# Experts streamed by slots, a ring of fifteen units, six parts, thirty tiles split, normalising moved to ScalarE

**Trace summary.** How to read it: one execution, slowest core, us unless ns; L and a number is a source line. 1 busy time by engine, 2 the same in 40 slices (tenths; PEclk the granted TensorE clock), 3 DMA queues, 4 the chain that set the end, 5 groups by cost and what they waited for, 6 DMA issues and landing times.

```text
span 336.4 us, 6704 instructions
## 1 busy us (share of the span) xinstructions
PE 320.3 (95%) x1749; PEld 254.3 (76%) x1749; DVE 284.4 (85%) x778; ACT 229.4 (68%) x561; POOL 94.4 (28%) x130
## 2 busy tenths in 40 slices
PE   6967999899999999999999999999999999999895
PEld 6955434586786886886886877864599999999795
DVE  3998987979989889899899898875869999999366
ACT  1697795498695875976976976916767777777500
POOL 3000000022832031032031222311188666665000
PEclk9999999999999999999999999999999999999999
DMA  6999988699999999999999999996050000000024
GB/s 198 368 410 417 350 317 267 203 381 411 338 399 383 355 361 399 385 392 340 391 407 355 394 385 358 405 428 262 0 190 1 2 0 0 0 0 0 1 95 156
DMA packets 23541, 88.32 MB, mean 263 GB/s; under 512 B 3040, under 2 KB 3936, under 8 KB 21984
## 3 DMA queue, kind: packets, MB, share of 16 engines
q1 hardware_dynamic: 22400, 84.41, 66.4%
q0 software_dynamic: 1120, 3.67, 2.8%
HBM read 84.40 MB, written 3.67 MB: 262 GB/s over the span
## 4 chain that ended last, share of the span: by engine, by line
PE 84%; DVE 7%; ACT 5%; issue 1%; POOL 1%; DVEq 0%; POOLq 0%; ACTq 0%
PE banks L1306 12%; PE banks L1308 12%; PE banks L1307 12%; PE banks L1364 11%; PE banks L1372 10%; PE banks L1281 7%; PE banks L1290 7%; PE banks L1334 4%; PE banks L1403 4%; PE banks L1220 2%; DVE adj_lo L995 1%; ACT sq L520 1%; ACT adj_hi L573 1%; PE banks L1266 1%; DVE sc L694 1%
## 5 line engine op out<-in xcount | busy, mean ns | idle before, releaser
L995 DVE TENSOR_TENSOR adj_lo<-raw,adj_hi 128x1024 fp32r<-128x1024 f32 x98 | 116.6, 1227 | 11.8 <-ACT adj_hi L573 8.9
L573 ACT ACTIVATE adj_hi<-raw 128x1024 fp32r<-128x1024 f32 x98 | 102.5, 1068 | 24.0 <-PE banks L1308 14.7
L1306 PE MATMUL banks<-adj_hi,xt_hi 128*128 128x512 f32 x196 | 80.9, 413 | 1.9 <-DVE adj_lo L995 1.9
L1308 PE MATMUL banks<-adj_hi,xt_lo 128*128 128x512 f32 x196 | 76.7, 391 | 0.0
L1307 PE MATMUL banks<-adj_lo,xt_hi 128*128 128x512 f32 x196 | 76.5, 390 | 0.0
L1121 DVE TENSOR_TENSOR f_w<-weff,ws 128x1028 f32<-128x1028 f32 (+1 forms) x41 | 49.6, 1211 | 5.8 <-POOL f_h L501 2.6
L501 POOL COPY f_h<-h 128x128 f32 x80 | 46.6, 614 | 24.1 <-PE banks L1364 17.7
L1306 PEld LDWEIGHTS banks<-adj_hi,xt_hi 128*128 128x128 f32 x196 | 36.8, 188 | 13.0 <-issue 4.6
L1307 PEld LDWEIGHTS banks<-adj_lo,xt_hi 128*128 128x128 f32 x196 | 36.9, 188 | 8.3 <-issue 1.4
L1308 PEld LDWEIGHTS banks<-adj_hi,xt_lo 128*128 128x128 f32 x196 | 36.8, 188 | 8.2
L1364 PE MATMUL banks<-f_h,f_w 128*128 128x128 f32 x320 | 42.2, 275 | 0.3 <-issue 0.3
(11 more groups left out here) (210 smaller groups left out, 371.0 us busy)
## 6 DMA issues: line engine op xcount, KB each, us to landing
raw<-adj_t SPq DMA_DIRECT2D x112, 512.0 KB, 5.8
weff<-wr_t SPq DMA_DIRECT2D x4, 2056.0 KB, 16.3
raw<-adj_t SPq DMA_DIRECT2D x8, 1024.0 KB, 7.3
xm<-x SPq DMA_DIRECT2D x4, 512.0 KB, 6.5
xt_in<-x_t SPq DMA_DIRECT2D x4, 512.0 KB, 8.2
xr<-x_rows POOLq DMA_DIRECT2D x8, 256.0 KB, 4.9
x_dram<-xr POOLq DMA_DIRECT2D x6, 256.0 KB, 4.1
xm<-x_dram SPq DMA_DIRECT2D x1, 1536.0 KB, 6.6
```

The source lines that it names most:

```text
L573: nc.scalar.activation(adj_hi[:, part_of(par, h), :], unit[h % RING], ACT.Copy).then_inc(hi_made, 1)
L995: V.tensor_tensor(adj_lo[:, at, :], unit[h % RING], adj_hi[:, at, :].bitcast(F32), ALU.subtract).then_inc(lo_made, 1)
L1306: T.matmul(bank[par][:, :], xt_hi[:, t, :], hi, start=(t == 0), stop=False)
L1308: mm = T.matmul(bank[par][:, :], xt_lo[:, t, :], hi, start=False, stop=False)
```

**Timings so far.**

- time, median of 3: 337.79 us
- the profiled execution: 337.88 us, span 336.4 us
- TensorE busy: 320.3 us (95%)
- VectorE busy: 284.4 us (85%)
- ScalarE busy: 229.4 us (68%)
- GpSimd busy: 94.4 us (28%)
- moved by DMA: 88.32 MB, 263 GB/s over the span
- chain that ended last: PE 84%, DVE 7%, ACT 5%

**Reference program.**

```python
def gnn(x, adj, weight, bias):                  # x is 4096 x 128, adj is 4096 x 4096
    h = proj(mobius_matvec(weight, x, 1.0), 1.0)
    h = proj(mobius_add(h, proj(expmap0(bias[None, :], 1.0), 1.0), 1.0), 1.0)
    support_t = adj @ logmap0(h, 1.0)
    h = proj(expmap0(support_t, 1.0), 1.0)
    return proj(expmap0(relu(logmap0(h, 1.0)), 1.0), 1.0)

def ffn(x, route_id, Wi, bi, Wr, br, Ws, bs, Wo, bo):
    route = repeat(route_id, 64)                # one expert for each 64 tokens
    h = relu(x @ Wi.T + bi)                     # 128 -> 256
    for l in range(2):
        shared = h @ Ws[l, 0].T + bs[l, 0]
        routed = h @ Wr[l, route].T + br[l, route]
        h = relu(shared + routed + h)
    return h @ Wo.T + bo                        # 256 -> 128

x = x + gnn(layernorm(x), adj, ...)
x = x + ffn(layernorm(x), ...)
```

**Modification.** Thirty tiles of each block are split rather than 28, so two stay native; the halves of `adj_hi` and `adj_lo` stand in six parts rather than four. The ring takes fifteen units, a whole block but for its native tiles. The room for it was that of all experts' weights: these are no longer kept in SBUF, and SyncE loads the weights of each slot's expert (526 KB) when the slot comes, into a ring of four. The normalising of block b-2 leaves VectorE for ScalarE, as an activation with scale and bias; VectorE makes the negated mean for it and GpSimd the product. The pieces of row work stand at later chunks.

```diff
-PART = 4
+PART = 6
-SPLIT = CHUNKS - 1
-HALVES = SPLIT * SUBS
-RING = HALVES // 2
+HALVES = CHUNKS * SUBS - 1
+SPLIT_TILES = HALVES * SK
+RING = HALVES
...
-ACT_SUPPORT_AT, ACT_SQUARES_AT, ACT_RELU_SQUARES_AT, ACT_FINAL_AT, ACT_TANH_AT = 1, 2, 3, 4, 6
+ACT_SUPPORT_AT, ACT_SQUARES_AT, ACT_NORMALISE_AT, ACT_RELU_SQUARES_AT, ACT_FINAL_AT, ACT_TANH_AT = 2, 3, 3, 4, 5, 7
...
-DVE_NORMALISE_AT, DVE_MAX_AT, DVE_GAINS_AT, DVE_X2_AT = 2, 4, 5, 6
-PE_ROWS_AT, PE_TURN_AT = 0, 2
-SLOTS_AT, TABLES_AT = 21, 25
+DVE_MAX_AT, DVE_GAINS_AT, DVE_X2_AT = 5, 6, 7
+PE_ROWS_AT, PE_TURN_AT = 0, 4
+SLOTS_AT, TABLES_AT = 20, 22
...
-        weff = sb("weff", [P, LAYERS * KH, E1, HB])
...
+        f_r = [sb(f"f_r{n}", [P, LAYERS * KH * HB]) for n in range(4)]
...
             def load_block(b, par):
+                if isinstance(b, int) and b == 0:
+                    return
                 for h in range(HALVES):
-                    if isinstance(b, int) and b == 0 and h < RING:
-                        continue
-                    if isinstance(b, int) and b * HALVES + h - RING < HALVES:
-                        sp.wait_ge(first_used, b * HALVES + h - RING + 1)
+                    if isinstance(b, int) and b == 1:
+                        sp.wait_ge(first_used, h + 1)
                     else:
-                        sp.wait_ge(lo_made, (b - 1) * HALVES + h - RING + 1)
-                    sp.dma_start(unit[h % RING], adj_t[bass.ds(b, 1), :, h * SW:(h + 1) * SW].rearrange("a p n -> (a p) n")
-                                 ).then_inc(unit_loaded[h % RING], 16)
+                        sp.wait_ge(lo_made, (b - 2) * HALVES + h + 1)
+                    sp.dma_start(unit[h], adj_t[bass.ds(b, 1), :, h * SW:(h + 1) * SW].rearrange("a p n -> (a p) n")
+                                 ).then_inc(unit_loaded[h], 16)
...
-            for lk in range(1, LAYERS * KH):
-                load_experts(lk)
...
+            def load_slot(s, n):
+                value = registers(mybir.EngineType.SP, dve_rows, s, 1, EXPERTS)[0]
+                wait(sp, w_summed, s - 3)
+                sp.dma_start(f_r[n][:, :], wr_t[bass.ds(value, 1), :, :].rearrange("a p n -> (a p) n")).then_inc(wr_loaded[n], 16)
+
+            sp.wait_ge(meta_ready, 1)
             sp.wait_ge(half_used, (BLOCKS - 1) * HALVES)
+            for s in range(8):
+                load_slot(s, s % 4)
             sp.wait_ge(x2_stored, (BLOCKS - 2) * 16)
             for n in range(H0_PARTS - 4, H0_PARTS):
                 h0_waits(sp, n)
             sp.dma_start(x2.rearrange("p (b n) -> p b n", n=ROWS), x2_dram.rearrange("b p n -> p b n")).then_inc(x2_loaded, 16)
+            with sp.Fori(2, SLOTS // 4) as quad:
+                for n in range(4):
+                    load_slot(quad * 4 + n, n)
...
+                pool.wait_ge(rstd_ready, b + 1)
+                nc.gpsimd.tensor_tensor(shift_b[:, :, :], neg_b[:, :, :], rstd_b[:, :, :], ALU.mult).then_inc(shift_ready, 1)
...
+            def normalise(b, par):
+                act.wait_ge(shift_ready, b + 1)
+                wait(act, ln_turned, b)
+                for q in range(TILES):
+                    ins = nc.scalar.activation(ln_out[:, q * D:(q + 1) * D], xr[:, par, q, :], ACT.Identity,
+                                               bias=shift_b[:, q, :], scale=rstd_b[:, q, :])
+                ins.then_inc(ln_ready, 1)
...
+                    V.tensor_scalar(neg_b[:, :, 0], mv_b[:, :, 0], -1.0, None, ALU.mult)
...
-                    if c == DVE_NORMALISE_AT and not (isinstance(b, int) and b < 2):
-                        normalise(b - 2, par)
...
-            def weight_sum(e, q, which):
-                return V.tensor_tensor(f_w[q][:, which.start * HB:which.stop * HB].rearrange("p (k n) -> p k n", n=HB),
-                                       weff[:, which, bass.ds(e, 1), :].rearrange("p k a n -> p k (a n)"),
-                                       ws[:, which, :], ALU.add)
-
-            def expert_weights(e, q):
-                weight_sum(e, q, slice(0, LAYERS * KH)).then_inc(w_summed, 1)
+            def expert_weights(slot, q):
+                dve.wait_ge(wr_loaded[q], (slot - q) * 4 + 16)
+                V.tensor_tensor(f_w[q][:, :], f_r[q][:, :], ws[:, :, :].rearrange("p k n -> p (k n)"), ALU.add).then_inc(w_summed, 1)
```

More of the change, by code:

```diff
@@ L41 @@
 SUBS = 2
-PART = 4
+PART = 6
 SW = CW // SUBS
 SK = CK // SUBS
-SPLIT = CHUNKS - 1
-HALVES = SPLIT * SUBS
-RING = HALVES // 2
+HALVES = CHUNKS * SUBS - 1
+SPLIT_TILES = HALVES * SK
+SPLIT_QUADS = (SPLIT_TILES + 3) // 4
+RING = HALVES
+FIRST_UNITS = 7
 LAYERS, EXPERTS = 2, 16
@@ L116, in build @@
         xm = sb("xm", [P, KT, D])
-        raw = sb("raw", [P, RING * SW + CW])
-        weff = sb("weff", [P, LAYERS * KH, E1, HB])
+        raw = sb("raw", [P, RING * SW + SW])
         ws = sb("ws", [P, LAYERS * KH, HB])
@@ L146, in build @@
         rstd_b = sb("rstd_b", [P, TILES, 1])
+        neg_b = sb("neg_b", [P, TILES, 1])
+        shift_b = sb("shift_b", [P, TILES, 1])
         later = rl[0:GROUPS, 0:GROUPS]
@@ L182, in build @@
             adj_hi = sb_split("adj_hi", [P, PART, SW])
-            xt_hi = sb_split("xt_hi", [P, SPLIT * CK, D])
-            xt_lo = sb_split("xt_lo", [P, SPLIT * CK, D])
+            xt_hi = sb_split("xt_hi", [P, SPLIT_TILES, D])
+            xt_lo = sb_split("xt_lo", [P, SPLIT_TILES, D])
         h0 = sb("h0", [P, KH, N])
+        f_r = [sb(f"f_r{n}", [P, LAYERS * KH * HB]) for n in range(4)]
         f_w = [sb(f"f_w{n}", [P, LAYERS * KH * HB]) for n in range(4)]
@@ L214, in build @@
         route_loaded = sem("route_loaded")
-        wr_loaded = [sem(f"wr_loaded{lk}") for lk in range(LAYERS * KH)]
+        wr_loaded = [sem(f"wr_loaded{n}") for n in range(4)]
         pool_step = sem("pool_step")
@@ L263, in build @@
         rstd_ready = sem("rstd_ready")
+        shift_ready = sem("shift_ready")
         ln_ready = sem("ln_ready")
@@ L329, in build, with halves_of, quad_of, unit_full @@
         unit = [raw[:, r * SW:(r + 1) * SW] for r in range(RING)]
-        last = raw[:, RING * SW:RING * SW + CW]
+        last = raw[:, RING * SW:RING * SW + SW]
+        def halves_of(c):
+            return [h for h in range(c * SUBS, (c + 1) * SUBS) if h < HALVES]
+        def quad_of(g):
+            return slice(4 * g, min(4 * g + 4, SPLIT_TILES))
         def part_of(par, half):
             return ((1 - par) * (HALVES % PART) + half) % PART
-        def unit_full(b, half):
-            return (2 * b + half // RING + 1) * 16
+        def unit_full(b):
+            return b * 16 + 16
         def h0_at(n):
@@ L379, in _, with load_first @@
             sp.dma_start(b_bc[:, :], bias.rearrange("(a n) -> a n", a=1).to_broadcast([P, D])).then_inc(b_loaded, 16)
-            for r in range(RING):
+            def load_first(r):
                 sp.dma_start(unit[r], adj_t[0, :, r * SW:(r + 1) * SW]).then_inc(unit_loaded[r], 16)
+            for r in range(FIRST_UNITS):
+                load_first(r)
             sp.dma_start(r_int[:, 0:GROUPS], route.rearrange("(a n) -> a n", a=1).to_broadcast([GROUPS, GROUPS])).then_inc(route_loaded, 16)
@@ L388, in _ @@
             sp.dma_start(ws[:, :, :], ws_t).then_inc(wload, 16)
[L390 to L395, removed]
+            for r in range(FIRST_UNITS, RING):
+                load_first(r)
+            sp.dma_start(last, adj_t[0, :, HALVES * SW:]).then_inc(last_loaded, 16)
             def load_block(b, par):
+                if isinstance(b, int) and b == 0:
+                    return
@@ L408, in load_block @@
[L408 to L411, removed]
-            blocks(sp, load_block)
-            for lk in range(1, LAYERS * KH):
-                load_experts(lk)
+                    if isinstance(b, int) and b == 1:
+                        sp.wait_ge(first_used, h + 1)
+                    else:
+                        sp.wait_ge(lo_made, (b - 2) * HALVES + h + 1)
@@ new lines, in load_block @@
+                    sp.dma_start(unit[h], adj_t[bass.ds(b, 1), :, h * SW:(h + 1) * SW].rearrange("a p n -> (a p) n")
+                                 ).then_inc(unit_loaded[h], 16)
+                sp.wait_ge(native_used, b)
+                sp.dma_start(last, adj_t[bass.ds(b, 1), :, HALVES * SW:].rearrange("a p n -> (a p) n")
+                             ).then_inc(last_loaded, 16)
+            blocks(sp, load_block)
+            def load_slot(s, n):
+                value = registers(mybir.EngineType.SP, dve_rows, s, 1, EXPERTS)[0]
+                wait(sp, w_summed, s - 3)
+                sp.dma_start(f_r[n][:, :], wr_t[bass.ds(value, 1), :, :].rearrange("a p n -> (a p) n")).then_inc(wr_loaded[n], 16)
@@ L449, in _ @@
                                     pattern=[[-1, GROUPS]], channel_multiplier=1).then_inc(consts_made, 1)
-            nc.gpsimd.memset(weff[:, :, EXPERTS, :], 0.0).then_inc(ws_made, 1)
             pool.wait_ge(x_loaded[3], 16)
@@ L569, in split_hi @@
             def split_hi(b, par, c):
```

(65 more changed lines are left out.)

**Effect.** The kernel now needs 3.2% more time.

The kernel takes 348.52 us after the change (median of 4 runs, 346.89 to 349.84) against 337.72 us before (median of 4): a ratio of 1.0324, interval 1.0284 to 1.0364. It is 10.8 us slower. The profiled execution took 346.89 us, the fastest of the four, with a span of 345.4 us, so the traces show 9.0 us of the loss.

A forecast was written before the change was run, and what follows sets the result against it. The prediction took TensorE to bound the blocks and the slots, with the slots unchanged. Two more split tiles in each of seven blocks gave 337.8 - 2.4 = 335.4 us, range 333.0 to 338.8 us.

The forecast's parts named there:

- TensorE sets the pace, and two more split tiles save 0.34 us a block, 2.4 us in all.: Blocks: TensorE is always busy; a split tile costs 0.69 us against 0.86 us native, saving 2.4 us over seven blocks.
- Row work at later chunks uses up some of the lead.: Blocks: moving the row work to later chunks takes some of the lead; no size was given.
- VectorE stays near 27.09 of 30 us: Blocks: VectorE gains a 1.23 us unit, loses 1.39 us of normalising; ScalarE rises from about 76% to 88%.
- The way to the other side: Block ends: row work delays the next units, TensorE waits 0.6 us in seven blocks, 339.6 us; chance of slower 0.19.
- Four slots of lead, 7.1 us, hide a load, so the slots stay as they were.: Slots: 526 KB per 1.77 us slot needs 297 GB/s, under 394 GB/s; 7.1 us of lead hides loads, stage unchanged.
- The deeper ring takes away ScalarE's waits for loads, six parts much of its waits for TensorE's units, and GpSimd's extra product is off the path.: Blocks: most of ScalarE's 8.7 us load waits and much of its 14.7 us for TensorE go, both slack; GpSimd costs nothing.

**Why the prediction was wrong.**

The prediction was 335.4 us, faster; the kernel takes 348.5 us, slower by 10.8 us. **The main cause is the place of one small operation.** The change moved the turn on TensorE, which transposes the normalised rows of an earlier block, to the end of chunk 4 (a chunk is four tiles, two units, and both are counted from 0), and ScalarE's copy of the turned rows to the end of chunk 5, behind its units 10 and 11. ScalarE works ahead of TensorE by up to six units, one for each part of `adj_hi`, but at this copy it has to stand until TensorE has done unit 9, so that at most two units of lead are left. Before, the copy stood behind unit 9 and the turn behind TensorE's unit 5: four units of lead were kept, and the copy never waited. After, ScalarE waits 16.6 us for the turn in six blocks, VectorE then waits for ScalarE and TensorE for VectorE, and blocks 3 to 7 take 25.49 us each instead of 23.62 us. With the turn put one chunk earlier and nothing else changed, ScalarE's wait is gone, a block takes 23.18 us and the kernel 336.3 us: 12.2 us less, more than the whole loss.

Point by point:

- *TensorE sets the pace, and two more split tiles save 0.34 us a block, 2.4 us in all.* The price of a tile was right: two native tiles took 1.73 us, split products followed 0.23 us apart. But TensorE did not set the pace: it was busy 27.85 us of a 30 us stretch of the blocks, and waited. With the turn one chunk earlier and the load of x2 behind all slots' weights, blocks 3 to 7 take 0.44 us less than before each, a little more than reckoned. Block 1 gains far more, 22.65 us instead of 25.46 us: before the change TensorE began it late (it waited 1.57 us there for the first `adj_lo`), and after it goes from block 0's native tiles straight on. Of that 2.8 us all but 0.34 us was left out of the sum. Whether the six parts or the deeper ring brought it was not tried.
- *"Row work at later chunks uses up some of the lead."* This is the step that failed; it was given no price. The lead was treated as a pool of busy time (ScalarE from 76% to 88%), and the new chunk numbers were not set against each other across engines. Busy time was beside the point: with the normalising moved back to VectorE, ScalarE had 10 us less to do, waited 9.4 us longer for the turn, and the kernel took 348.1 us.
- *VectorE stays near 27.09 of 30 us, since the normalising that leaves it, 4 x 0.35 = 1.39 us a block, pays for the unit; ScalarE rises to 88%.* Near enough: with the turn one chunk earlier, VectorE is busy 27.82 us and ScalarE 25.88 us (86%) of the same 30 us. But 0.35 us is one instruction's record, and the records overlap: in six blocks the normalising kept VectorE busy for 6.8 us, 1.13 us a block, so it did not quite pay for the unit. On ScalarE it took 10.0 us, 1.67 us a block rather than 1.4 us.
- *The way to the other side: VectorE's row work at the end of a block leaves the next block's first units late, 339.6 us.* The symptom was seen, since TensorE does wait there (1.01 us at the start of one block), but not its cause or size. With the turn earlier, the row work stood at the same chunk and TensorE waited no more for `adj_lo` between 84 and 220 us. The row work does harm only once the lead is gone. TensorE also waited ahead of it, at the end of the block (0.56 us).
- *Four slots of lead, 7.1 us, hide a load, so the slots stay as they were.* Wrong where a large load stands in the queue, right elsewhere. The 1.5 MB load of x2 is issued between the weights of slots 7 and 8, and slot 8's weights took 8.94 us to land; TensorE paused for 2.26 us in the profiled run. With x2 loaded behind all weights the kernel took 344.8 us, 3.7 us less; slot 8's weights landed in 5.5 us, and from the first slot to the end of the span it was 90.9 us against 91.2 us before the change. The rate (297 GB/s reckoned, 306 GB/s read) was sound; the queue ahead of a load was not counted. The Trainium skill, "DMA: Bandwidth & Descriptors", section "Queues, rings and completion order", says that on each DMA engine descriptors are consumed in ring order; the 8.94 us behind x2, against 5.5 us without it, agree with that.
- *The deeper ring takes away ScalarE's waits for loads, six parts much of its waits for TensorE's units, and GpSimd's extra product is off the path.* Right: over the blocks the 8.7 us of waiting for loads went, the 14.7 us for TensorE's units became 9.2 us, and TensorE shows no wait there for loads or GpSimd.

With the turn one chunk earlier and x2 loaded last, the kernel takes 331.1 us, ratio 0.9809 to before, so what is left of the change is worth 6.6 us. The late turn and the early load of x2 together cost 17.4 us, 12.2 and 3.7 us of them each alone. The 1.5 us that only the pair gives lie in the slots: with the turn early, the pause before slot 8 was 3.40 us rather than 2.26 us and the clock fell behind it, so that moving x2 took 5.2 us off the time (336.3 to 331.1 us) rather than 3.7 us. Why the pause was longer there is not shown. Nor is it why the 3.7 us exceed the 2.5 us by which the slots shortened in the profiled runs: the profiled run of the kernel after was its fastest, with a mean granted clock of 0.999, and the other three showed 0.990 to 0.995 and took 1.6 to 3.0 us longer; where their clock fell is not known.

**What to carry to other kernels.**

When an engine works ahead of another through a ring of n parts, every place in its order where it waits for the other cuts that lead down to the distance in the program between the two. In this kernel a lead of six units was cut to two. So write both orders side by side, in units, and check each such pair when the ring or the chunk numbers change; busy shares don't show it. And a ring's depth hides a load only if nothing longer stands ahead of it in its queue: put large loads that are needed late behind the small ones that are needed soon.

**What the runs showed of the hardware that was not expected.**

A pause of TensorE can cost more than its length. In the kernel with only the turn put one chunk earlier, TensorE waited 3.40 us for the weights of slot 8; after it the granted clock was 0.65 in the window of 256 to 258 us, 0.50 from 258 to 260 us (the 1.2 GHz level) and 0.99 from 260 to 262 us, and the first two groups of eight matmuls had records of 1.82 and 1.91 us instead of 1.06 us. By those, it lost 1.82 + 1.91 - 2 x 1.06 = 1.6 us beside the pause. In the profiled run of the kernel after, the pause was 2.26 us and the granted clock stayed at 1.00, and so it did with the normalising back on VectorE, where the pause was 3.15 us. Nor does it take one long pause: with the turn early and x2 last, the clock stood at 0.50 from 27 to 29 us, ahead of the blocks, behind four pauses of 0.30 to 1.00 us. The Trainium skill, "TensorE: Matmul & The Clock Gate", section "Part 1: The HAM clock gate", says that "the default state is throttled, and activity releases the throttle"; the fall to 0.50 behind idle time and the return under work agree with it.
